# Final results of three query groups moved to GpSimd, with group 0's placed between two small roots, and the output stores put in a new order

## The chip, the cores and the metric

One Trainium2 chip, all 8 cores running the same program on different data. The metric is device time in microseconds (us) of the slowest core, as the median of several executions. A profile is one execution recorded by the hardware; its rows are those of the slowest core (core 1), with times counted from the start of that core's span. Engines are named as in the profile: PE (TensorE matmul), PEld (its weight loads), ACT (ScalarE), DVE (VectorE), POOL (GpSimd), SP (SyncE, which here issues DMAs). A letter q behind an engine's name is its instruction queue.

## The reference

One transformer-like block on x of shape (4, 384, 64, 64). The part the change touches is the feed-forward at the end, on tokens t of 384 channels:

```python
w_fc   = kron(c_fc_1, c_fc_2)       # (1536,32) x (1,12)
w_proj = kron(c_proj_1, c_proj_2)   # (32,1536) x (12,1)
t = t + gelu(layernorm(t) @ w_fc.T) @ w_proj.T
```

Because both weights are Kronecker products, the kernel folds each token's 384 normalised channels with c_fc_2 to 32 numbers `u`, multiplies up to 1536, applies gelu, multiplies down to 32 numbers `z`, and spreads these over 384 channels: `out[32 x 12] = t + z (outer) p2`. Ahead of it stand a normalisation, a single-head attention over 4096 positions and a projection, whose result is `xtok` before the last step.

## The kernel before

Each core takes one image and, of its 4096 positions, the queries of one half: 2048 tokens, as four groups of 512 (`NG = 4`), each of four tiles of 128 tokens (`TPC = 4`). A tile's result is 128 x 384 f32, 192 KB; a group's is 768 KB; a core writes 3 MB.

All engines run programs written out by hand, with semaphores between them. Phase a prepares, phase b is the attention, phase c the projection of groups 1 to 3 and the feed-forward of all four. In phase c:

- PE runs a loop over n = 0 to 50. Step n holds the up-projection `up(q, j)` with q, j = divmod(n, 12) (L752), for n < 48; after the lists `PRODUCTS_AT` and `LAST_TURN_AT`, some matmuls of `project` (L727) and transposes; at the steps in `RESULT_AT` one `result` (L785); at n = 6, 10, 14, ... one third of a `down` projection (L761, whose last is at n = 50); at the steps in `Z_TURN_AT` a `turn_z` (L771). `turn_u` (L739) comes ahead of a group's first `up`.
- ACT runs the gelus (L1035) in the same order, three PSUM banks behind PE, and `copy_z(q)` (L1042) once the last `down` of group q is finished. `z` of group 2 is copied behind gelu 39, that of group 3 behind gelu 47.
- DVE runs, for q = 1 to 3, four tiles of `residual` (L1399, L1404, with `tile_moments` L1412 and `fold_tile` L1419 and L1422 of the tile before), then `normalise` (its last step `cvar`, L1429), `copy_zt(q - 2)` (L1454) for q >= 2, and `split_u(q)` (L1437 to L1443); `copy_u(q - 1)` (L1449) stands behind the first residual of group q >= 2. Behind all this come its `results`.
- POOL computes one small root per group, `rstd_c` (L1618), which waits for `cvar` and for which `split_u` waits.

There are two ways to a final result. In one, PE turns `z` to tokens (`turn_z`), DVE copies that to `ztok` (`copy_zt`), and POOL spreads it (four multiplications, L1609, into `spread`) and adds (four additions, L1613). In the other, PE multiplies `z` with a prepared matrix (`result`) and DVE adds (L1461) from PSUM. Groups 0 and 1 go the first way, 2 and 3 the second (`RESULTS_POOL = 2`). POOL takes up groups 0 and 1 behind the fourth root and the last `split_u`. SP issues nine stores in a fixed order and waits ahead of each for the results it holds: group 0 whole; first half of group 2; the halves of group 1; second half of group 2; the four tiles of group 3 one by one.

Of the kernel before, what the change touches and what calls it, by code (L numbers as in the profile page):

```python
# [24 lines left out]
ALU = mybir.AluOpType  # L25
# [9 lines left out]
P = 128  # L35
# [5 lines left out]
NG = OWN // CH  # L41
TPC = CH // P
SKIP = C - PD
NT = N // P
DFF, DR, DB = 1536, 32, 12
# [56 lines left out]
assert sum(PRODUCTS_AHEAD) + sum(PRODUCTS_AT) == (NG - 1) * TPC * TERMS  # L102


DOWN_AFTER, Z_COPY_AFTER, Z_TURN_AT, LAST_TURN_AT = 6, 15, (19, 31), (6, 8, 10)
RESULT_AT = (43, 44, 49)

# [16 lines left out]

RESULTS_POOL = 2

# [10 lines left out]
def result_bank(q, t):  # L143
    return TILE_BANKS[((NG - 1 + q - RESULTS_POOL) * TPC + t) % len(TILE_BANKS)]


def u_bank(q):
    return Z_BANK if q == 0 else TURN_BANK
# [64 lines left out]
def build(nc, A):  # L213
    ctx = ExitStack()
    with ctx:
        def sb(name, shape, dt=F32):
            return ctx.enter_context(nc.sbuf_tensor(name, shape, dt))

        def sem(name):
            return ctx.enter_context(nc.semaphore(name))  # L220
# [82 lines left out]
        ztok = sb("ztok", [P, 2, TPC, DR])  # L303
# [20 lines left out]
        def bank16(b, dt):  # L324
            return ps[:, b, :].bitcast(dt)
# [113 lines left out]
        spread_pool = sem("spread_pool")  # L439
        out_dve = sem("out_dve")  # L440
        out_pool = sem("out_pool")
        stored = sem("stored")
# [6 lines left out]
        @block.sync  # L449
        def _(sp):  # L450

            sp.dma_start(raw_qkv[:, :], A["w_qkv"]).then_inc(qkv_loaded, 16)
            for t in range(TPC):
                sp.dma_start(xtok[:, 0, t, :], xtok_v[:, t, :]).then_inc(first_arrived[t], 16)
            for j in range(NCH):
                if j >= EARLY_CHANNELS:
                    sp.dma_start(xch[:, ds(j * CH, CH)], A["x"][:, ds(j * CH, CH)]).then_inc(x_arrived[j], 16)
                if j >= 1:
                    sp.dma_start(xtok[:, j, :, :], xtok_v[:, j * TPC:(j + 1) * TPC, :]).then_inc(x_arrived[j], 16)

            scale_loads = [
                (raw_f, A["c_fc_1"].rearrange("(p j) a -> p (j a)", p=P)),
                (wp_raw[:, :, :], A["w_proj_t"].rearrange("(k p) o -> p k o", p=P)),
            ]
            loads = [
                (bn_mean, A["bn2_m"].partition_broadcast(P)), (shift_row[:, :], A["bn2_b"].partition_broadcast(P)),
                (sum_parts[:, :], A["sum_parts"]), (p2_row[:, :], A["p2_row"].partition_broadcast(P)),
                (fold[:, :], A["c2_row"].partition_broadcast(P)),
                (fc_raw[0:DR, :], A["fc1_t"]), (fc_raw[DR:2 * DR, :], A["fc1_t"]), (fc_raw[2 * DR:3 * DR, :], A["fc1_t"]),
                (p1t[:, 0:JT // 2, :], A["proj1_t"][0:DFF // 2].rearrange("(j p) a -> p j a", p=P)),  # L470
                (p1t[:, JT // 2:, :], A["proj1_t"][DFF // 2:].rearrange("(j p) a -> p j a", p=P)),
            ]
            assert (len(scale_loads), len(scale_loads) + len(loads)) == (N_SCALE_LOADS, N_LOADS)
            with nc.allow_non_contiguous_dma(reason="small vectors, once"):
                sp.dma_start(bn2[:, 0, :], A["bn2_g"].rearrange("(k p) -> p k", p=P)).then_inc(bn2_loaded, 16)
                sp.dma_start(bn2[:, 1, :], A["bn2_v"].rearrange("(k p) -> p k", p=P)).then_inc(bn2_loaded, 16)
                for dst, src in scale_loads:
                    sp.dma_start(dst, src).then_inc(scales_loaded, 16)
                for dst, src in loads:
                    sp.dma_start(dst, src).then_inc(w_loaded, 16)  # L480


            def store(first, count):

                sp.dma_start(out_v[:, first:first + count, :], xtok[:, first // TPC, first % TPC:first % TPC + count, :]
                             ).then_inc(stored, 16)

            sp.wait_ge(out_pool, TPC)
            store(0, TPC)
            sp.wait_ge(out_dve, TPC // 2)  # L490
            store(2 * TPC, TPC // 2)
            sp.wait_ge(out_pool, TPC + TPC // 2)
            store(TPC, TPC // 2)
            sp.wait_ge(out_pool, 2 * TPC)
            store(TPC + TPC // 2, TPC // 2)
            sp.wait_ge(out_dve, TPC)
            store(2 * TPC + TPC // 2, TPC // 2)
            for t in range(TPC):
                sp.wait_ge(out_dve, TPC + t + 1)
                store((NG - 1) * TPC + t, 1)  # L500
            sp.wait_ge(stored, 16 * (5 + TPC))

        @block.tensor
        def _(pe):
# [270 lines left out]
            def result(n):  # L775

                q, t = RESULTS_POOL + n // TPC, n % TPC
                pe.wait_ge(z_copied, q + 1)
                if n == 0:
                    pe.wait_ge(p2_ready, 1)  # L780
                if n < len(TILE_BANKS):
                    pe.wait_ge(x1_ready, NG * TPC + n + 1 - len(TILE_BANKS))
                else:
                    pe.wait_ge(out_dve, n + 1 - len(TILE_BANKS))
                mm(ps[:, result_bank(q, t), 0:C], zs[q % 2][:, t * P:(t + 1) * P], p2_parts[:, :], start=True, stop=True  # L785
                   ).then_inc(result_ready, 1)

            def phase_c():
                products = chain(*(project(q) for q in range(1, NG)))
                for n in range(NG * JT + DOWN_AFTER + 9 - JT):  # L790
# [9 lines left out]
                    if n < len(PRODUCTS_AT):  # L800
                        for _ in range(PRODUCTS_AT[n]):
                            next(products)
                    if n in RESULT_AT:
                        result(RESULT_AT.index(n))
                    done, step = divmod(n - DOWN_AFTER, 4)
                    if step == 0 and 0 <= done < NG * JT // 4:
                        down(*divmod(done, JT // 4))
                    if n in Z_TURN_AT:
                        turn_z(Z_TURN_AT.index(n))
                for n in range(len(RESULT_AT), (NG - RESULTS_POOL) * TPC):  # L810
                    result(n)
# [301 lines left out]
        def _(v):  # L1113
# [332 lines left out]
            def copy_u(q):  # L1446

                v.wait_ge(ut_ready, q + 1)
                v.tensor_copy(uc[:, q % 2, :], bank16(u_bank(q), F16)[0:3 * DR, 0:CH]).then_inc(ut_copied, 1)  # L1449

            def copy_zt(q):

                v.wait_ge(zt_ready, q + 1)
                v.tensor_copy(ztok[:, q % 2, :, :].rearrange("p t a -> p (t a)"),  # L1454
                              ps[:, TURN_BANK, Z_AT:Z_AT + TPC * DR]).then_inc(zt_copied, 1)

            def results(q):

                for t in range(TPC):
                    v.wait_ge(result_ready, (q - RESULTS_POOL) * TPC + t + 1)  # L1460
                    v.tensor_tensor(xtok[:, q, t, :], ps[:, result_bank(q, t), 0:C], xtok[:, q, t, :],  # L1461
                                    ALU.add).then_inc(out_dve, 1)

            def phase_c():
                copy_u(0)
                for step in range(len(FINISH_AT)):
                    finish_group(NG - 1, step)
                for q in range(1, NG):
                    for t in range(TPC):
                        residual(q, t)  # L1470
                        if t == 0 and q >= 2:
                            copy_u(q - 1)
                    normalise(q)
                    if q >= 2:
                        copy_zt(q - 2)
                    split_u(q)
                copy_u(NG - 1)
                for q in range(RESULTS_POOL, NG):
                    results(q)

# [46 lines left out]
            maxima(7)  # L1527
            phase_b()
            phase_c()

        @block.gpsimd
        def _(g):
# [69 lines left out]
            def results(q):  # L1602

                g.wait_ge(zt_copied, q + 1)
                if q >= 1:

                    g.wait_ge(out_pool, q * TPC)
                for t in range(TPC):
                    g.tensor_tensor(spread[:, t, :].rearrange("p (a b) -> p a b", b=DB), p2_row[:, :].rearrange("p (a b) -> p a b", b=DB),  # L1609
                                    ztok[:, q, t, :].unsqueeze(2).to_broadcast([P, DR, DB]), ALU.mult).then_inc(spread_pool, 1)  # L1610
                for t in range(TPC):
                    g.wait_ge(spread_pool, q * TPC + t + 1)
                    g.tensor_tensor(xtok[:, q, t, :], spread[:, t, :], xtok[:, q, t, :], ALU.add).then_inc(out_pool, 1)  # L1613

            def rstd_c(q, s):

                g.wait_ge(c_var, q + 1)
                g.tensor_tensor(crstd[:, s, :], cvar[:, s, :], expo[:, 0:TPC], ALU.pow).then_inc(c_rstd, 1)  # L1618
# [48 lines left out]
            rstd_c(0, 0)  # L1667
            rstd_c(1, 1)
            rstd_c(2, 0)
            rstd_c(3, 1)  # L1670
            g.wait_ge(u_split, NG * 4)
            results(0)
            results(1)


# [46 lines left out]
```

## Time and profile before

| | |
|---|---|
| time, median of 3 runs | 269.39 us (269.34 to 269.57) |
| time of the profiled execution | 269.41 us |
| span of its slowest core (core 1) | 267.6 us |
| spans of the 8 cores | 264.6 to 267.6 us |
| busy share of the span: PE, ACT, DVE, POOL | 88%, 71%, 75%, 62% |

The time of an execution is longer than the slowest core's span by what lies around it, 1.81 us in the profiled one. The busy shares are means over stages that differ; the change lies in the last 35 us.

### The profile page before, as it was taken

How to read it: one execution, taken by the hardware profiler on the slowest of the kernel's cores; microseconds unless marked ns; L12 is line 12 of the kernel's file. 1: busy time of each engine (PE TensorE's matmuls, PEld its weight loads, DVE VectorE, ACT ScalarE, POOL GpSimd, SP SyncE). 2: the span in 40 equal slices, each digit the busy share in tenths (PEclk: the TensorE clock that was granted, in tenths of full speed). 3: DMA queues.
4: the chain of work that ended last, by engine and by line, in shares of the span. 5: the costliest groups of instructions: out<-in, count | busy, mean ns of one | idle time of the engine just before them, and what ended most of it. 6: DMA issues, size and time to landing. Idle time of an engine off the chain costs nothing.

```text
span 267.6 us, 5933 instructions; the slowest of 8 cores (264.6 to 267.6 us)
## 1 busy us (share of the span) xinstructions
PE 234.8 (88%) x2240; PEld 162.7 (61%) x2240; DVE 199.4 (75%) x543; ACT 189.8 (71%) x298; POOL 167.1 (62%) x140
## 2 busy tenths in 40 slices
PE   1257879899889999999999999997999999999891
PEld 0246536687756767777776787785689554443230
DVE  0894998978889978878888787873358898968141
ACT  2039473586879789989899898978755676668940
POOL 0057458674079779987989879896766001102990
PEclk9999999999999999999999999998999999999997
DMA  6999999000000000520003300025002400000057
GB/s 115 250 279 270 266 218 153 6 0 2 0 0 2 2 0 5 88 34 0 2 2 61 59 2 0 4 34 87 2 2 46 74 0 0 2 1 1 2 198 272
DMA packets 13710, 17.03 MB, mean 64 GB/s; under 512 B 3473, under 2 KB 12818, under 8 KB 13682
## 3 DMA queue, kind: packets, MB, share of 16 engines
q1 hardware_dynamic: 11056, 13.05, 19.3%
q0 software_dynamic: 2112, 3.15, 7.3%
q10 hardware_dynamic: 514, 0.46, 1.1%
q8 instruction: 18, 0.29, 0.5%
q14 instruction: 10, 0.08, 0.1%
HBM read 10.36 MB, written 3.15 MB: 50 GB/s over the span
## 4 chain that ended last, share of the span: by engine, by line
PE 71%; issue 7%; ACT 7%; DVE 6%; POOL 4%; DMA 2%; ACTq 0%; DVEq 0%; POOLq 0%
PE ps L727 9%; PE ps L620 9%; PE ps L567 7%; PE ps L655 6%; PE ps L653 6%; PE ps L657 5%; PE ps L650 5%; PE ps L604 5%; PE ps L761 4%; PE ps L752 4%; DMA ident<-in_ident 2%; PE ps L576 2%; PE ps L785 2%; PE ps L541 2%; ACT vq L922 2%
## 5 line engine op out<-in xcount | busy, mean ns | idle before, releaser
L1627 POOL TENSOR_TENSOR pool<-pool 128x1024 f16<-128x1024 f32 x46 | 99.8, 2193 | 19.1 <-ACT pool L997 18.8
L1286 DVE TENSOR_REDUCE mxp<-ps 128x1 f32<-128x512 f32 x96 | 64.4, 689 | 11.6 <-PE ps L567 9.9
L997 ACT ACTIVATE pool<-ps 128x1024 f32<-128x1024 f32 x56 | 56.9, 1031 | 1.8 <-PE ps L620 1.8
L993 ACT ACTIVATE pool<-ps 128x1024 f16<-128x1024 f32 x46 | 47.3, 1029 | 13.9 <-PE ps L620 13.9
L653 PE MATMUL ps<-vs,pool 128*128 128x97 f16 x368 | 53.2, 207 | 0.4 <-DVEq L1215 0.4
L655 PE MATMUL ps<-vs,pool 128*128 128x96 f16 x368 | 53.1, 208 | 0.0
L657 PE MATMUL ps<-vs,pool 128*128 128x97 f16 x368 | 53.1, 206 | 0.0
L1035 ACT ACTIVATE pool<-ps,gelu_scale 128x512 f32<-128x512 f32 x48 | 31.1, 690 | 13.1 <-PE ps L752 12.9
L655 PEld LDWEIGHTS ps<-vs,pool 128*128 128x128 f16 x368 | 35.9, 98 | 6.9 <-issue 0.2
L653 PEld LDWEIGHTS ps<-vs,pool 128*128 128x128 f16 x368 | 35.7, 97 | 6.0 <-issue 0.9
L567 PE MATMUL ps<-ks,qs 96*128 96x512 bf16 x96 | 36.5, 382 | 0.5 <-DVE mxp L1286 0.4
L620 PE MATMUL ps<-qs,ks 99*128 99x512 bf16 x112 | 33.7, 382 | 3.2 <-ACT pool L997 2.3
L657 PEld LDWEIGHTS ps<-vs,pool 128*128 128x128 f16 x368 | 36.4, 99 | 0.0
L1618 POOL TENSOR_TENSOR crstd<-cvar,expo 128x4 f32<-128x4 f32 x4 | 5.2, 1310 | 35.8 <-DVE cvar L1429 35.8
L1291 DVE TENSOR_REDUCE mxp<-ps 128x1 f32<-128x512 f32 x32 | 20.6, 685 | 7.3 <-PE ps L576 7.0
L650 PEld LDWEIGHTS ps<-vq,pool 128*128 128x128 f32 x160 | 20.5, 192 | 1.5
L650 PE MATMUL ps<-vq,pool 128*128 128x97 f32 x160 | 20.2, 272 | 0.0
L604 PEld LDWEIGHTS ps<-vq,pool 128*128 128x128 f32 x128 | 18.2, 206 | 1.2
L752 PE MATMUL ps<-uc,fc 96*128 96x512 f16 x48 | 17.1, 383 | 1.1 <-ACT pool L1035 0.6
L604 PE MATMUL ps<-vq,pool 128*128 128x97 f32 x128 | 17.8, 285 | 0.0
L1535 POOL TENSOR_TENSOR rstd<-var,expo 128x4 f32<-128x4 f32 x8 | 8.1, 1016 | 13.5 <-DVE var L1278 13.5
L1399 DVE SCALAR_TENSOR_TENSOR xtok<-ps,top,xtok 128x384 f32<-128x384 f32 x16 | 9.7, 608 | 8.8 <-PE ps L727 8.8
(181 smaller groups left out, 463.5 us busy)
## 6 DMA issues: line engine op xcount, KB each, us to landing
xtok<-in_xtok SPq DMA_DIRECT2D x7, 768.0 KB, 14.2
xtok<-shift_row POOLq DMA_DIRECT2D x4, 768.0 KB, 6.7
out<-xtok SPq DMA_DIRECT2D x4, 384.0 KB, 3.2
wide<-in_x SPq DMA_DIRECT2D x6, 192.0 KB, 14.0
xtok<-in_xtok SPq DMA_DIRECT2D x4, 192.0 KB, 6.2
out<-xtok SPq DMA_DIRECT2D x1, 768.0 KB, 3.8
out<-xtok SPq DMA_DIRECT2D x4, 192.0 KB, 3.0
wp_raw<-in_w_proj_t SPq DMA_DIRECT2D x1, 576.0 KB, 9.2
```

The lines of the kernel that those rows point to most:

```text
L567: mm(ps[:, MAX_BANKS[n % 2], :], qs[0:NSTK, ds(seg // 2 * CH + t * P, P)], ks[0:NSTK, c * CH:(c + 1) * CH], start=True, stop=True).then_in ...
L604: last = mm(acc_tile(0, t), early_p[:, kt % EARLY_RING, t * P:(t + 1) * P], full_values(kt), start=(kt == 0 and t == 0), stop=(kt == EARLY ...
L620: last = mm(ps[:, 2 * (i % 2) + h, :], ks[0:NROW, kt * P:(kt + 1) * P], qs[0:NROW, ds(g * CH, CH)], start=True, stop=True)
L650: last = mm(acc, p32[:, i % RING, at:at + P], full_values(kt), start=first, stop=final, skip_group_check=True)
L653: mm(acc, p_hi[:, i % RING, at:at + P], vs[:, kt, 0:PD + 1], start=first, stop=False, skip_group_check=True)
L655: mm(acc[:, 0:PD], p_hi[:, i % RING, at:at + P], vs[:, kt, VLO:VP], start=False, stop=False, skip_group_check=True)
L657: last = mm(acc, p_lo[:, i % RING, at:at + P], vs[:, kt, 0:PD + 1], start=False, stop=final, skip_group_check=True)
L993: act.activation(p_hi[:, i % RING, :].rearrange("p (h n) -> p h n", h=KPU), scores, ACT.Exp, scale=SCALE).then_inc(high_act, 1)
L997: act.activation(p32[:, i % RING, :].rearrange("p (h n) -> p h n", h=KPU), scores, ACT.Exp, scale=SCALE).then_inc(exp_done, 1)
L1035: act.activation(gel[:, j, :], ps[:, UP_BANKS[n % len(UP_BANKS)], :], ACT.Gelu, scale=gelu_scale[:, 0:1]).then_inc(g_ready, 1)
L1286: v.tensor_reduce(mxp[:, t, c:c + 1], ps[:, MAX_BANKS[n % 2], :], AX.X, ALU.max).then_inc(mx_free, 1)
L1627: g.tensor_tensor(p_lo[:, i % RING, :], p32[:, i % RING, :], p_hi[:, i % RING, :], ALU.subtract).then_inc(low_pool, 1)
```

## The change

Groups 0, 1 and 2 go to POOL, and group 3 alone to PE and DVE. POOL's results of group 0 stand between its third and its fourth root; those of groups 1 and 2 behind the last `split_u`. PE drops the four `result`s of group 2 and gets a third `turn_z`, at n = 44; the `result`s of group 3 all stand behind the loop. DVE gets a third `copy_zt` behind its last `copy_u`, with a wait for POOL's use of the same `ztok` slot, and loses four additions. SP issues seven stores in another order.

```diff
-DOWN_AFTER, Z_COPY_AFTER, Z_TURN_AT, LAST_TURN_AT = 6, 15, (19, 31), (6, 8, 10)
-RESULT_AT = (43, 44, 49)
+DOWN_AFTER, Z_COPY_AFTER, Z_TURN_AT, LAST_TURN_AT = 6, 15, (19, 31, 44), (6, 8, 10)
+RESULT_AT = ()
-RESULTS_POOL = 2
+RESULTS_POOL = 3
             sp.wait_ge(out_pool, TPC)
             store(0, TPC)
-            sp.wait_ge(out_dve, TPC // 2)
+            sp.wait_ge(out_pool, 2 * TPC)
+            store(TPC, TPC)
+            sp.wait_ge(out_dve, 1)
+            store((NG - 1) * TPC, 1)
+            sp.wait_ge(out_pool, 2 * TPC + TPC // 2)
             store(2 * TPC, TPC // 2)
-            sp.wait_ge(out_pool, TPC + TPC // 2)
-            store(TPC, TPC // 2)
-            sp.wait_ge(out_pool, 2 * TPC)
-            store(TPC + TPC // 2, TPC // 2)
+            sp.wait_ge(out_dve, 2)
+            store((NG - 1) * TPC + 1, 1)
             sp.wait_ge(out_dve, TPC)
+            store((NG - 1) * TPC + 2, TPC // 2)
+            sp.wait_ge(out_pool, 3 * TPC)
             store(2 * TPC + TPC // 2, TPC // 2)
-            for t in range(TPC):
-                sp.wait_ge(out_dve, TPC + t + 1)
-                store((NG - 1) * TPC + t, 1)
-            sp.wait_ge(stored, 16 * (5 + TPC))
+            sp.wait_ge(stored, 16 * 7)
...
             def copy_zt(q):
                 v.wait_ge(zt_ready, q + 1)
+                if q >= 2:
+                    v.wait_ge(spread_pool, (q - 1) * TPC)
...
                 copy_u(NG - 1)
+                copy_zt(NG - 2)
                 for q in range(RESULTS_POOL, NG):
                     results(q)
...
-                                    ztok[:, q, t, :].unsqueeze(2).to_broadcast([P, DR, DB]), ALU.mult).then_inc(spread_pool, 1)
+                                    ztok[:, q % 2, t, :].unsqueeze(2).to_broadcast([P, DR, DB]), ALU.mult).then_inc(spread_pool, 1)
...
             rstd_c(2, 0)
+            results(0)
             rstd_c(3, 1)
             g.wait_ge(u_split, NG * 4)
-            results(0)
             results(1)
+            results(2)
```

## Rows read from the trace of the kernel before

**Rows 1.** The page's first line.
```profile
span 267.6 us, 5933 instructions; the slowest of 8 cores (264.6 to 267.6 us)
```
**Rows 2.** The end by windows: stretch; its length and engines' busy times; PEclk, DMA share, GB/s.
```profile
262.00:262.50 0.50, 0.00 (x0) 0.00 (x0) 0.26 (x1) 0.00 (x0) 0.00 (x0) 1.00 0.18 68
...
263.00:266.50 3.50, 0.00 (x0) 0.00 (x0) 0.00 (x0) 0.00 (x0) 0.00 (x0) 0.60 1.03 370
266.50:267.00 0.50, 0.00 (x0) 0.00 (x0) 0.00 (x0) 0.00 (x0) 0.00 (x0) 0.50 0.41 145
```
**Rows 3.** Timeline of SP's store issues (start, length), two of nine.
```profile
261.52 0.37 SPq L485 DMA_DIRECT2D out<-xtok  x1
...
261.94 0.47 SPq L485 DMA_DIRECT2D out<-xtok  x1
```
**Rows 4.** Timeline of POOL, 225 to 268 us: start, length, what; idle time before.
```profile
232.06 1.31 POOL L1618 TENSOR_TENSOR crstd<-cvar,expo 128x4 f32<-128x4 f32 x1 [10.34 <-DVE cvar L1429]
244.89 1.31 POOL L1618 TENSOR_TENSOR crstd<-cvar,expo 128x4 f32<-128x4 f32 x1 [11.52 <-DVE cvar L1429]
247.20 3.25 POOL L1609 TENSOR_TENSOR pool<-p_row,ztok 128x384 f32<-128x384 f32 x4 [1.00 <-DVE us L1443]
...
254.42 3.25 POOL L1609 TENSOR_TENSOR pool<-p_row,ztok 128x384 f32<-128x384 f32 x4
257.63 3.87 POOL L1613 TENSOR_TENSOR xtok<-pool,xtok 128x384 f32<-128x384 f32 x4
```
**Rows 5.** Timeline of DVE over the same stretch.
```profile
233.27 0.29 DVE L1454 COPY ztok<-ps 128x128 f32<-128x128 f32 x1 [0.18 <-PE ps L771]
...
234.07 0.28 DVE L1443 TENSOR_TENSOR us<-uf,us 128x128 f16<-128x128 f32 x1
...
237.42 0.42 DVE L1449 COPY uc<-ps 96x512 f16<-96x512 f16 x1 [1.95 <-PE ps L739]
...
238.88 0.60 DVE L1419 SCALAR_TENSOR_TENSOR wide<-xtok,cmv,fold 128x384 f32<-128x384 f32 x1
...
241.10 0.60 DVE L1419 SCALAR_TENSOR_TENSOR wide<-xtok,cmv,fold 128x384 f32<-128x384 f32 x1
...
246.84 0.28 DVE L1443 TENSOR_TENSOR us<-uf,us 128x128 f16<-128x128 f32 x1
...
259.76 2.49 DVE L1461 TENSOR_TENSOR xtok<-ps,xtok 128x384 f32<-128x384 f32 x4 [0.23 <-PE ps L785]
```
**Rows 6.** The chain that ended last, where the last group's up-projection begins.
```profile
247.63 0.43 DVE uc L1449
```
**Rows 7.** Timelines of PE and ACT, 225 to 268 us.
```profile
244.38 0.98 PE L771 MATMUL ps<-sum_parts,wide 128*128 128x32 f32 x8
...
252.83 0.81 PE L785 MATMUL ps<-binv_row,wide 128*128 128x384 f32 x2
253.48 0.38 PE L752 MATMUL ps<-uc,fc 96*128 96x512 f16 x1
253.69 0.81 PE L785 MATMUL ps<-binv_row,wide 128*128 128x384 f32 x2
...
256.29 0.69 ACT L1035 ACTIVATE pool<-ps,gelu_scale 128x512 f32<-128x512 f32 x1 [0.27 <-PE ps L752]
```
**Rows 8.** Timelines of POOL and DVE, 70 to 80 us; last, line L1461: duration min/median/max.
```profile
73.26 2.37 POOL L1592 TENSOR_TENSOR xm_lo<-skip,xm_hi 128x1152 f16<-128x1152 f32 x1 [9.58 <-ACT xm_hi L944]
...
74.36 1.68 DVE L1202 TENSOR_TENSOR xm_hi<-xm_hi,binv_row 128x384 f32<-128x384 f32 x1
76.07 0.56 DVE L1204 TENSOR_TENSOR shift_row<-shift_row,xm_hi 128x384 f32<-128x384 f32 x1
...
L1461 DVE TENSOR_TENSOR xtok<-ps,xtok x8: 557/558/558, 253.7 to 261.7; 128x384 f32<-128x384 f32 x8
```
**Rows 9.** Windows of PE: busy time, PEclk, DMA share, GB/s.
```profile
183.00:186.00 3.00, 1.79 (x25) 0.87 0.29 46
186.00:189.00 3.00, 3.00 (x18) 0.56 0.00 0
```

## The prediction, made before the changed kernel was run

> **What bounds the kernel now.** I read the end first and go backwards. The windows of the last 6 us [rows 2] show all compute engines done by 262.5 while the DMA share stays at 1.0 and 370 GB/s until 266.7: the kernel ends on a backlog of stores, not on arithmetic. Bytes start at about 262.41 (68 GB/s over half a microsecond is 34 KB, or 0.09 us at 370 GB/s, so 262.50 - 0.09) and end at 266.70 (72 KB past 266.50). What drains there is the store issued at 261.52 and the five behind it [rows 3]: by the code the second halves of groups 1 and 2 and the four tiles of group 3, 8 tiles of 192 KB, 1.573 MB; at 370 GB/s that is 4.25 us, which fits 262.41 to 266.66. So three numbers describe the end: 0.89 us from issue to first byte (261.52 to 262.41), 4.25 us of bytes, and 0.9 us from the last byte to the span's end at 267.6 [rows 1, 2].
>
> Why does half of the output leave only then? POOL. It takes up its eight tiles at 247.20, behind the last `split_u`, and finishes at 257.63 + 3.87 = 261.50 [rows 4]; SP's fixed order holds everything else behind that. Ahead of it POOL mostly idles: 10.34 and 11.52 us before its third and fourth root [rows 4].
>
> The second bound lies earlier. The last `split_u` ends at 246.84 + 0.28 = 247.12 [rows 5], POOL starts at 247.20 [rows 4], and the chain passes over DVE's copy of the last `u` at 247.63 [rows 6] into the last up-projections. DVE works without a gap from 237.42 to there, while the same copy had to wait 1.95 us for PE [rows 5]. So a delay of DVE after 237.4 moves everything behind it, one for one; one ahead of it is swallowed up to 1.95 us.
>
> **The change part by part.**
>
> *POOL's group 0 early.* The third root ends at 233.37 [rows 4], `ztok` is there at 233.56 [rows 5], so POOL starts at about 233.64. A group costs 7.1 us (3.21 from 254.42 to 257.63, then 3.87) [rows 4]: it ends at 240.7 undisturbed. The fourth root waits behind it but is wanted at 244.89 [rows 4], 4.2 us later: cost nothing. Group 0's store then leaves near 241, with no other transfer to meet.
>
> *What this meets on DVE.* These 7.1 us now run beside group 3's residual chain. Rows 8 show what can happen: POOL's addition ran from 73.26 to 75.63; DVE's L1202, a `tensor_tensor` with both inputs in SBUF, was issued at 74.36 and took 1.68 us, ending 0.41 us after POOL's, where its twin L1204 took 0.56. It waited out the POOL instruction. DVE's additions with one input in PSUM do not: all eight L1461 took 557 to 558 ns beside a busy POOL [rows 8]. In group 3's chain the large instruction with two SBUF inputs is `fold_tile`'s L1419, at 238.88 and 241.10 [rows 5]; POOL's additions (0.97 us each) fill 236.9 to 240.7, and later if POOL itself has to wait. A hit costs the rest of the addition less 0.15 (0.56 - 0.41): 0 to 0.82 us. One hit is likely, the second only if POOL has slipped past 241.1, and after a late first hit it falls mostly beyond POOL's end. Bounds for the sum: 0 and 1.64. I take one hit at about its middle, 0.45 us. L1443 at 234.07 [rows 5] also has two SBUF inputs and waits for the first multiplication (about 0.25 us), but ahead of the 1.95 us cover: nothing.
>
> The Trainium skill (SBUF — State Buffer, "Who interferes with whom") states the wait as a lock taken for a whole instruction, and adds that DVE's copies and casts can contend too, when they run in a mode that takes both ports. By that, the two casts of `split_u` would wait as well; what that makes of the time is the third case below. Where they don't, its sum is mine.
>
> *PE and ACT.* Between the up-projections at n = 43 and 47 PE drops two `result`s and gets one `turn_z`; the one at n = 49 and the one behind the loop stood in waits for ACT. A `result` pushes the next `up` back by 0.65 us (252.83 to 253.48), a turn by 0.81 (its record, 0.98, ends about 0.17 after the next instruction starts, as the `result`'s 0.81 does) [rows 7]. PE saves 1.30 - 0.81 = 0.49. The last gelu started at 256.29 behind a wait for PE of 0.27 [rows 7] and two similar ones before it, so ACT can follow: I take 0.48; bounds 0.27 (only that last wait) and 0.65. The last `copy_z` and group 3's results come earlier by as much: DVE's first addition at 259.76 - 0.48 = 259.28, done at 259.84, the fourth at 261.77, each plus the 0.45 above.
>
> *POOL's groups 1 and 2.* They start at 247.20 as groups 0 and 1 did. The third turn runs behind `up` 44, 253.05 to 254.03; the copy ends at about 254.36 (0.29 [rows 5]), and POOL is free for its second group at 254.42 as before [rows 4]. Even; POOL ends at 261.5 again. A lateness here is covered, because its last store now stands last: its turn on the DMA comes at 263.95, so POOL could end 1.5 us later. The wait that `copy_zt` gets (POOL's four multiplications of group 0) is met near 237; queued behind it on DVE is only group 3's first addition, five microseconds later. The four dropped additions on DVE ran in idle time: nothing.
>
> *The stores.* At 259.87 SP issues group 3's first tile; then come half of group 2, a tile, two tiles, half of group 2: 8 tiles, 1.573 MB again. Issues follow at 0.42 us [rows 3], each ready 0.89 later, against 0.53 us of bytes per tile. The tightest is the pair of tiles: issued 261.80, ready 262.69, its turn at 262.89. So the bytes run unbroken from 260.76 to 265.01, and the span ends at 265.9.
>
> **Sum**, on the profiled execution: the last 1.573 MB start at 260.76 in place of 262.41, a gain of 1.65; less 0.45 for the hit, 1.2 us. The span becomes 266.4, the time 269.41 - 1.2 = 268.2. The profiled execution stands 0.02 over the median, so this is 268.2 for the median too.
>
> **The cases.**
>
> 1. *One wait, as above:* 268.2, by its size from 267.8 to 268.7. For it: rows 8, and an L1419 that falls where POOL adds. Chance 0.62.
> 2. *No wait:* DVE issues just ahead of a POOL instruction, and POOL does the waiting. 269.41 - 1.65 = 267.8, 267.6 with the whole 0.65 of PE. 0.17.
> 3. *Waits pile up:* both L1419 wait in full, 1.64; the casts of `split_u` too, which by three multiplications and their own times puts L1443 at about 236.5 and group 3's first statistics 0.2 past 237.42. 268.9 to 269.6: the gain is eaten. 0.13, of which 0.04 still faster by over 0.2%.
> 4. *Slower, the clock:* PE now idles twice for 0.7 us between the last `up` and the results of group 3, where `result`s stood. Behind a stretch in which PE was busy for 1.79 of 3 us, this trace shows a granted clock of 0.56, near the lower level of 1.2 GHz, with PE then busy throughout [rows 9]. If it fell here, group 3's results, 0.64 apart (2.49 for four [rows 5]), would come at 1.28: the last 2.6 us later, at 264.8; two stores of 1.06 us of bytes behind it give 264.8 + 0.9 + 2.1 + 0.9 = 268.7 and a time of 270.5, or 271.5 with the last `down` slowed as well. It decides from 1.4 us of delay, two of four results. Against it: the gaps are short. 0.06.
> 5. *Slower, the fourth root:* `split_u` waits for a root that stands behind POOL's group 0. It needs POOL to run past 244.8 and then 1.2 us more, 12.4 us for work of 7.1. 0.02.
>
> Faster by over 0.2% (0.54 us, about what a measurement of this kernel can tell from no change): 0.62 + 0.17 + 0.04 = 0.83; within: 0.09; slower: 0.06 + 0.02 = 0.08. For 8 in 10 the range takes in cases 1 and 2 and the lower part of 3: 267.5 to 269.0.
>
> **What would show it.** The stores: seven issues, the first near 241, then no idle DMA from 0.9 us behind group 3's first addition to the end, at 370 GB/s, over about 4.25 us. The hit: L1419 with a maximum of 0.7 to 1.4 us in group 3 where all were 0.6, and POOL's additions beside it lengthened. The end of the last `split_u` moved from 247.12 by just that. The gelus behind group 3's second `down` with shorter waits for PE. The forecast fails if `fold_tile` waits more than once, if the DMA idles between the last stores, or if PE's clock falls ahead of group 3's results.

## The result, and the profile after

The changed kernel took 268.42 us (median of 5, 267.68 to 268.66) against 269.57 for the one before on the same chip: a ratio of 0.9955, with an interval of 0.9940 to 0.9971. That is 1.2 us less (0.8 to 1.6). Forecast were 1.2 us and 268.2, with a range of 267.5 to 269.0. Ratios, here and below, are to the kernel before on the same chip and leave out the few executions in which half of the chip ran slow at a lower clock; the medians count them, so that a time and its ratio can differ by 0.2 us.

In the profiled execution the slowest core is now core 3. The page's first line stands against [rows 1]:

```profile
span 266.9 us, 5934 instructions; the slowest of 8 cores (263.4 to 266.9 us)
```

POOL's timeline, against [rows 4] (line numbers have moved by a few: L1622 is the root, L1613 the multiplications, L1617 the additions):

```profile
232.20 1.30 POOL L1622 TENSOR_TENSOR crstd<-cvar,expo 128x4 f32<-128x4 f32 x1 [10.34 <-DVE cvar L1430]
233.77 3.30 POOL L1613 TENSOR_TENSOR pool<-p_row,ztok 128x384 f32<-128x384 f32 x4 [0.27 <-DVE ztok L1457]
237.03 4.19 POOL L1617 TENSOR_TENSOR xtok<-pool,xtok 128x384 f32<-128x384 f32 x4
245.76 1.32 POOL L1622 TENSOR_TENSOR crstd<-cvar,expo 128x4 f32<-128x4 f32 x1 [4.55 <-DVE cvar L1430]
248.09 3.25 POOL L1613 TENSOR_TENSOR pool<-p_row,ztok 128x384 f32<-128x384 f32 x4 [1.00 <-DVE us L1444]
251.29 3.86 POOL L1617 TENSOR_TENSOR xtok<-pool,xtok 128x384 f32<-128x384 f32 x4
255.32 3.25 POOL L1613 TENSOR_TENSOR pool<-p_row,ztok 128x384 f32<-128x384 f32 x4 [0.17 <-DVE ztok L1457]
258.53 3.85 POOL L1617 TENSOR_TENSOR xtok<-pool,xtok 128x384 f32<-128x384 f32 x4
```

Group 0 now fills part of the idle time ahead of the fourth root, which still finds POOL idle for 4.55 us. Its additions take 4.19 us where those of group 1 take 3.86: they lose 0.33 us to something. DVE's timeline over the same time, against [rows 5], shows to what:

```profile
233.93 0.77 DVE L1441 CAST us<-uf 128x128 f16<-128x128 f32 x1
234.62 0.88 DVE L1442 CAST us<-uf 128x128 f16<-128x128 f32 x1
235.42 0.94 DVE L1444 TENSOR_TENSOR us<-uf,us 128x128 f16<-128x128 f32 x1
...
237.56 0.42 DVE L1450 COPY uc<-ps 96x512 f16<-96x512 f16 x1
...
239.01 1.34 DVE L1420 SCALAR_TENSOR_TENSOR wide<-xtok,cmv,fold 128x384 f32<-128x384 f32 x1
...
241.98 0.60 DVE L1420 SCALAR_TENSOR_TENSOR wide<-xtok,cmv,fold 128x384 f32<-128x384 f32 x1
...
247.72 0.28 DVE L1444 TENSOR_TENSOR us<-uf,us 128x128 f16<-128x128 f32 x1
248.52 0.42 DVE L1450 COPY uc<-ps 96x512 f16<-96x512 f16 x1 [0.52 <-PE ps L740]
254.95 0.29 DVE L1457 COPY ztok<-ps 128x128 f32<-128x128 f32 x1 [6.01 <-PE ps L772]
260.18 2.49 DVE L1464 TENSOR_TENSOR xtok<-ps,xtok 128x384 f32<-128x384 f32 x4 [4.93 <-PE ps L786]
```

`split_u` of group 2 meets POOL's multiplications: 0.77, 0.88 and 0.94 us, where in group 3 the last of them takes 0.28. The idle time of 1.95 us ahead of the `u` copy [rows 5] is gone; the copy is issued 5.36 us behind the start of the third root, as before (237.56 - 232.20 and 237.42 - 232.06). Then the first `fold_tile` (L1420 now) takes 1.34 us in place of 0.60. That is the meeting, once, for 0.74 us, and so it is on all eight cores (maxima of 1.34 to 1.35).

The end, against [rows 2], in the windows of the last bytes:

```profile
261.00:261.50 0.50, 0.50 (x3) 0.33 (x2) 0.41 (x2) 0.00 (x0) 0.50 (x2) 1.00 0.00 0
261.50:262.00 0.50, 0.50 (x2) 0.00 (x0) 0.50 (x1) 0.00 (x0) 0.50 (x1) 1.00 0.75 255
262.00:265.50 3.50, 0.08 (x1) 0.00 (x0) 0.59 (x2) 0.00 (x0) 0.38 (x1) 1.00 1.02 368
265.50:266.00 0.50, 0.00 (x0) 0.00 (x0) 0.00 (x0) 0.00 (x0) 0.00 (x0) 1.00 0.86 307
```

And against [rows 3], SP's issue of group 3's first tile, from which these bytes run:

```profile
260.76 0.35 SPq L485 DMA_DIRECT2D out<-xtok  x1
```

Bytes start at 261.66 (255 GB/s over half a microsecond is 0.34 us at 370), 0.90 behind the issue at 260.76, and run unbroken to 265.9: 4.3 us, and 1.0 more to the span's end.

Where did the time come from? Piece by piece, before and after:

| piece | before (core 1) | after (core 3) | gain |
|---|---|---|---|
| start to third root | 232.06 | 232.20 | -0.14 |
| third root to end of last `split_u` | 15.06 | 15.80 | -0.74 |
| to DVE's first addition for group 3 | 12.64 | 12.18 | 0.46 |
| from there to the span's end | 7.84 | 6.72 | 1.12 |

The last three make 0.84 in this pair of executions, the medians 1.2; the first piece, which no edit in this document touches, runs from 231.6 to 233.7 us over the nine profiles.

### The profile page after: what moved, and what is told of

It is laid out like the page before. It is cut to its first block, busy times and chain, and to the rows that moved or that the text cites. A ratio compares the mean times of both kernels' runs of the same rounds, so it can differ in the third digit from the quotient of the medians.

```text
span 266.9 us, 5934 instructions; the slowest of 8 cores (263.4 to 266.9 us)
## 1 busy us (share of the span) xinstructions
PE 233.0 (87%) x2240; PEld 162.6 (61%) x2240; DVE 200.2 (75%) x540; ACT 189.9 (71%) x298; POOL 174.5 (65%) x148
## 4 chain that ended last, share of the span: by engine, by line
PE 68%; DVE 9%; issue 8%; ACT 7%; POOL 4%; DMA 2%; ACTq 0%; POOLq 0%; DVEq 0%
PE ps L621 9%; PE ps L728 8%; PE ps L568 7%; PE ps L656 6%; PE ps L654 6%; PE ps L658 5%; PE ps L651 5%; PE ps L605 5%; PE ps L762 3%; PE ps L753 3%; PE ps L577 2%; DMA ident<-in_ident 2%; PE ps L542 2%; ACT vq L923 2%; PE ps L596 2%
## 5 line engine op out<-in xcount | busy, mean ns | idle before, releaser
L568 PE MATMUL ps<-ks,qs 96*128 96x512 bf16 x96 | 36.5, 382 | 0.5 <-DVE mxp L1287 0.4
L1622 POOL TENSOR_TENSOR crstd<-cvar,expo 128x4 f32<-128x4 f32 x4 | 5.2, 1312 | 28.9 <-DVE cvar L1430 28.9
L651 PEld LDWEIGHTS ps<-vq,pool 128*128 128x128 f32 x160 | 20.5, 192 | 1.5
L651 PE MATMUL ps<-vq,pool 128*128 128x97 f32 x160 | 20.2, 272 | 0.0
L605 PEld LDWEIGHTS ps<-vq,pool 128*128 128x128 f32 x128 | 19.2, 216 | 1.5 <-issue 0.3
L605 PE MATMUL ps<-vq,pool 128*128 128x97 f32 x128 | 18.8, 296 | 0.0
L577 PE MATMUL ps<-ks,qs 96*128 96x512 bf16 x32 | 14.2, 512 | 2.2 <-DVE mxp L1292 1.9
```

Source lines behind the costliest of these rows:

```text
L568: mm(ps[:, MAX_BANKS[n % 2], :], qs[0:NSTK, ds(seg // 2 * CH + t * P, P)], ks[0:NSTK, c * CH:(c + 1) * CH], start=True, stop=True).then_in ...
L605: last = mm(acc_tile(0, t), early_p[:, kt % EARLY_RING, t * P:(t + 1) * P], full_values(kt), start=(kt == 0 and t == 0), stop=(kt == EARLY ...
L651: last = mm(acc, p32[:, i % RING, at:at + P], full_values(kt), start=first, stop=final, skip_group_check=True)
```

## Experiments

The theory is that of the forecast: the kernel ends on a backlog of stores, so that the time is set by when the last 1.6 MB may start; group 0's place on POOL sets it free, and the price is one DVE instruction that waits out a POOL instruction. The rivals: the gain comes from PE's dropped `result`s; or from the order of stores; or the price is something other than that wait.

**POOL's additions kept out of `fold_tile`'s way.** The changed kernel, with

```diff
                 for t in range(TPC):
                     g.wait_ge(spread_pool, q * TPC + t + 1)
+                    if q == 0 and t >= 2:
+                        g.wait_ge(centred, (NG - 1) * TPC + t - 1)
```

> The changed kernel, with two waits more on POOL: its third and fourth addition of group 0 wait until DVE's first and second fold_tile of group 3 (L1420) are done. Theory (DVE's instruction with two SBUF inputs waits out the POOL instruction that it meets): POOL no longer adds when the first L1420 is issued, all of them take 0.60 us, the last split_u comes 0.74 us earlier, and so does the end: about 0.7 us under the changed kernel, 267.7. Rival (the 0.74 us come from something else that runs at the time, or from POOL's and DVE's sharing SBUF by the byte): the same additions still run inside the same chain, the delay is spread, not gone, and the time stays within 0.2 us of the changed kernel.

Measured: 267.86 us, ratio to before 0.9925 (0.9908 to 0.9943), 0.8 us under the changed kernel by the ratios (0.2 to 1.4 with their intervals combined). POOL's timeline shows the third root, two additions, a gap, and the third addition:

```profile
232.37 1.30 POOL L1624 TENSOR_TENSOR crstd<-cvar,expo 128x4 f32<-128x4 f32 x1 [10.34 <-DVE cvar L1430]
...
237.20 1.95 POOL L1619 TENSOR_TENSOR xtok<-pool,xtok 128x384 f32<-128x384 f32 x2
239.93 1.00 POOL L1619 TENSOR_TENSOR xtok<-pool,xtok 128x384 f32<-128x384 f32 x1 [0.78 <-DVE wide L1420]
```

DVE's shows the first two `fold_tile`s of group 3, the first of them in that gap, and the end of the last `split_u`:

```profile
239.19 0.60 DVE L1420 SCALAR_TENSOR_TENSOR wide<-xtok,cmv,fold 128x384 f32<-128x384 f32 x1
...
241.41 0.60 DVE L1420 SCALAR_TENSOR_TENSOR wide<-xtok,cmv,fold 128x384 f32<-128x384 f32 x1
...
247.16 0.28 DVE L1444 TENSOR_TENSOR us<-uf,us 128x128 f16<-128x128 f32 x1
```

The same additions, now in the gaps: all `fold_tile`s take 0.60 to 0.62 us, on all eight cores, and from the third root to the end of the last `split_u` it takes 15.07 us again (232.37 to 247.44; 15.06 in the kernel before, 15.80 in the changed one). The 0.74 us is back: the delay was the meeting itself.

**One long addition.** The changed kernel, with

```diff
+                if q == 0:
+                    g.wait_ge(spread_pool, TPC)
+                    g.tensor_tensor(xtok[:, 0, :, :], spread[:, :, :], xtok[:, 0, :, :], ALU.add).then_inc(out_pool, TPC)
+                    return
                 for t in range(TPC):
```

> The changed kernel, with POOL's four additions of group 0 (128x384) as one instruction of 128x1536. Theory (the whole instruction is waited out): it runs from 237.0 to 240.7 or 240.9 in the changed kernel's time, the first L1420 of group 3 is issued at 239.0 and ends 0.4 behind it: 2.0 to 2.3 us in place of 1.34, and the end comes 0.7 to 1.0 us later than the changed kernel's, 269.1 to 269.4. Rival (POOL and DVE share by the byte or the element): the same bytes pass at the same rate, L1420 stays near 1.3 us and the time within 0.2 us of the changed kernel.

Measured: 270.78 us, ratio 1.0034 (1.0020 to 1.0048): 2.1 us over the changed kernel by the ratios, more than twice what was expected. The wait itself is as forecast. POOL's long addition in its timeline:

```profile
238.73 3.44 POOL L1617 TENSOR_TENSOR xtok<-pool,xtok 128x1536 f32<-128x1536 f32 x1
```

And DVE's `fold_tile` in its own:

```profile
240.53 2.06 DVE L1420 SCALAR_TENSOR_TENSOR wide<-xtok,cmv,fold 128x384 f32<-128x384 f32 x1
```

DVE's instruction ends at 242.59, 0.42 behind POOL's 242.17: the number of [rows 8] (0.41) again, though POOL's instruction is 3.6 times as long as a single addition. So a whole instruction is waited out, and sharing by the byte is excluded. But that explains 0.72 us. The rest shows on PE, in its timeline:

```profile
250.29 0.42 PE L740 MATMUL ps<-ident_h,us 128*96 128x128 f16 x4 [1.31 <-DVE us L1444]
251.23 0.87 PE L753 MATMUL ps<-uc,fc 96*128 96x512 f16 x3 [0.52 <-DVE uc L1450]
```

And in its windows (busy time; PEclk, DMA share, GB/s):

```profile
249.00:252.00 3.00, 1.19 (x7) 0.98 0.02 5
252.00:255.00 3.00, 3.00 (x12) 0.50 0.00 0
```

PE waited 1.31 us for the late `split_u` and 0.52 for the `u` copy, and then its granted clock stood at half, 1.2 GHz, for 3 us. In the changed kernel the same two waits were 0.60 and 0.52 us, and the clock stayed at 1.00. DVE's timeline has the `u` copy and the additions for group 3:

```profile
250.75 0.42 DVE L1450 COPY uc<-ps 96x512 f16<-96x512 f16 x1 [0.52 <-PE ps L740]
...
263.55 2.49 DVE L1464 TENSOR_TENSOR xtok<-ps,xtok 128x384 f32<-128x384 f32 x4 [4.93 <-PE ps L786]
```

From the copy to the first addition it took 12.80 us (250.75 to 263.55); in the changed kernel 11.66 (248.52 to 260.18). The two prices, 0.72 and 1.14, make 1.9 of the 2.1 us.

**The same with PE kept busy.** Eight matmuls more, on data that is there anyway, ahead of the last `turn_u`:

```diff
                     if j == 0 and q < NG:
+                        if q == NG - 1:
+                            pe.wait_ge(x1_ready, NG * TPC)
+                            for _ in range(8):
+                                mm(ps[:, TILE_BANKS[0], 0:C], xc[1][:, 0, 0, 0:P], wp_hi[:, 0, :], start=True, stop=True)
                         turn_u(q)
```

> The kernel with POOL's four additions of group 0 as one long instruction, and on PE eight more matmuls (128x384 f16 into a PSUM bank that nobody reads until it is overwritten), 1.3 us of work placed where PE otherwise waits for the last split_u. In the long-addition run PE idled there for 1.31 us, the granted clock was then 0.50 over 252 to 255, and the stretch from the copy of the last u to DVE's first final addition took 12.8 us where the changed kernel takes 11.7. Theory (that 1.1 us is the clock's fall behind the longer idle time): with PE busy the clock stays at 1.00, the stretch is 11.7 again, and the time comes 1.0 to 1.2 us under the long-addition run, a ratio to before of 0.999. Rival (the long wait shifts ACT, DVE or POOL against each other and that costs the 1.1 us): the stretch stays at 12.8 and the time at the long-addition run's.

Measured: 269.02 us, ratio 0.9984 (0.9971 to 0.9996), against 1.0034 without the matmuls: 1.3 us less, with 1.47 us of matmuls more on PE. The matmuls in PE's timeline:

```profile
247.22 1.47 PE L797 MATMUL ps<-wp_hi,fc_raw 128*128 128x384 f16 x8
```

The first `fold_tile` of group 3 (its wait is as long as before), the `u` copy and the additions for group 3 in DVE's:

```profile
238.94 2.05 DVE L1424 SCALAR_TENSOR_TENSOR wide<-xtok,cmv,fold 128x384 f32<-128x384 f32 x1
...
249.16 0.42 DVE L1454 COPY uc<-ps 96x512 f16<-96x512 f16 x1 [0.52 <-PE ps L740]
...
260.81 2.49 DVE L1468 TENSOR_TENSOR xtok<-ps,xtok 128x384 f32<-128x384 f32 x4 [4.93 <-PE ps L786]
```

And PE's windows (busy time; PEclk, DMA share, GB/s) over the stretch where the clock had stood at half, which begins 1.6 us earlier in this execution:

```profile
249.00:252.00 3.00, 2.48 (x17) 1.00 0.02 5
252.00:255.00 3.00, 2.61 (x17) 1.00 0.00 0
```

The stretch is 11.65 us again (249.16 to 260.81), the clock 1.00. The second half of the long addition's price was the clock.

**Group 0 early, and nothing else of the change.** The kernel before, with

```diff
             rstd_c(2, 0)
+            results(0)
             rstd_c(3, 1)
             g.wait_ge(u_split, NG * 4)
-            results(0)
             results(1)
```

> The kernel before with one part of the change alone: POOL's results of group 0 between its third and fourth root. Results of groups 2 and 3 stay with PE and DVE, and the nine stores keep their order. Theory (the end is the backlog of stores behind POOL's last result): POOL ends 7.2 us earlier, at 254.3 plus the 0.74 of the meeting with DVE. Ahead of the last 2 us only the second half of group 2 and the tiles of group 3 are left, and the last tile leaves right behind its addition at 262.26 + 0.74 = 263.0: span 263.0 + 0.03 + 0.89 + 0.53 + 0.9 = 265.35, 2.2 us under before, 267.3, and about 1.1 us under the changed kernel. Rival (the gain comes from group 2's leaving PE, which lets the gelus run ahead by 0.48 us, and from the new order of stores): nothing of that is in here, and the time is before's plus 0.74, 270.3.

Measured: 267.36 us, ratio 0.9910 (0.9893 to 0.9927): 2.4 us under before, twice the gain of the whole change. POOL's last additions in its timeline:

```profile
250.97 3.88 POOL L1613 TENSOR_TENSOR xtok<-pool,xtok 128x384 f32<-128x384 f32 x4
```

DVE's last four:

```profile
260.33 2.49 DVE L1461 TENSOR_TENSOR xtok<-ps,xtok 128x384 f32<-128x384 f32 x4 [0.23 <-PE ps L785]
```

And the windows of the last bytes:

```profile
261.00:261.50 0.50, 0.50 (x3) 0.26 (x2) 0.50 (x1) 0.00 (x0) 0.00 (x0) 1.00 0.93 338
261.50:264.00 2.50, 0.73 (x3) 0.12 (x1) 1.16 (x3) 0.00 (x0) 0.00 (x0) 1.00 1.03 367
264.00:264.50 0.50, 0.00 (x0) 0.00 (x0) 0.00 (x0) 0.00 (x0) 0.00 (x0) 1.00 0.52 188
```

POOL is through at 254.85; the last bytes leave at 264.25, 1.4 us behind the last addition (262.82), about what one tile needs. There is hardly a backlog left: six tiles, from 261.04 (338 GB/s over half a microsecond is 0.46 us at 370), where the changed kernel has eight to send from 261.66.

**The change without its early group 0.** The changed kernel, with `results(0)` back behind `g.wait_ge(u_split, NG * 4)`.

> The changed kernel with POOL's results of group 0 back behind the last split_u, so that all three groups stand there. Theory (POOL's end sets the backlog): POOL works without a break from 247.2 for 3 x 7.2 us to 268.7, and the last half group's store ends 0.03 + 0.89 + 1.06 + 0.9 later: span 271.6, 4 us over before, 273.5. Rival (PE's dropped results and the order of stores carry the gain): as the changed kernel without the meeting of POOL and DVE, 267.7.

Measured: 274.46 us, ratio 1.0168 (1.0145 to 1.0192), 4.5 us over before. POOL's last additions in its timeline:

```profile
265.45 3.84 POOL L1617 TENSOR_TENSOR xtok<-pool,xtok 128x384 f32<-128x384 f32 x4
```

The windows of the last bytes:

```profile
268.00:268.50 0.50, 0.00 (x0) 0.00 (x0) 0.00 (x0) 0.00 (x0) 0.50 (x2) 0.50 0.37 135
268.50:272.00 3.50, 0.00 (x0) 0.00 (x0) 0.00 (x0) 0.00 (x0) 0.79 (x1) 0.50 1.02 366
```

Half a microsecond more than the 4 expected: I had counted one half group behind POOL's end, but three tiles of group 3 stand in SP's order behind the first half of group 2, which POOL finishes near 267.4. Seven tiles, 3.7 us, drain from 268.3. The backlog again; PE's relief is in this kernel too and gains nothing here. The run is also a control for the meeting on DVE: with POOL idle at that time, the three instructions of `split_u` take 0.23, 0.22 and 0.28 us again and every `fold_tile` of group 3 0.60 or 0.61.

**The order of stores alone.** The kernel before, with

```diff
             sp.wait_ge(out_pool, TPC + TPC // 2)
             store(TPC, TPC // 2)
-            sp.wait_ge(out_pool, 2 * TPC)
-            store(TPC + TPC // 2, TPC // 2)
             sp.wait_ge(out_dve, TPC)
             store(2 * TPC + TPC // 2, TPC // 2)
             for t in range(TPC):
+                if t == 2:
+                    sp.wait_ge(out_pool, 2 * TPC)
+                    store(TPC + TPC // 2, TPC // 2)
                 sp.wait_ge(out_dve, TPC + t + 1)
                 store((NG - 1) * TPC + t, 1)
```

> The kernel before with another order of its last six stores and nothing else: the second half of group 2 (its fourth addition ends at 259.54) and the first two tiles of group 3 (260.3, 261.0) no longer stand behind the second half of group 1, which POOL finishes at 261.50; that one goes between the second and third tile of group 3. Theory (the end is a backlog, bytes that could have left earlier): from the first half of group 1, issued at 259.61, the DMA runs unbroken over 10 tiles, 5.3 us from 260.5 to 265.8, and the span ends 0.9 later at 266.7: 0.9 us under before, 268.7. Rival (the end hangs on POOL's last result and a fixed time behind it, so that only POOL's shorter work counts): POOL ends where it did, and the time is before's within 0.2 us.

Measured: 268.61 us, ratio 0.9965 (0.9952 to 0.9977): 0.9 us from moving one store in a list. The windows:

```profile
260.00:260.50 0.50, 0.50 (x3) 0.27 (x2) 0.50 (x1) 0.00 (x0) 0.50 (x2) 1.00 0.85 301
...
261.00:265.00 4.00, 0.23 (x1) 0.00 (x0) 0.73 (x2) 0.00 (x0) 0.05 (x1) 0.80 1.03 365
265.00:265.50 0.50, 0.00 (x0) 0.00 (x0) 0.00 (x0) 0.00 (x0) 0.00 (x0) 0.50 0.93 338
```

The bytes run from 260.1 to 265.5 without the gap in [rows 2] around 262. POOL's work is untouched here and the time moved all the same, so this run's rival is out: the order of stores is a cause of its own. This order is not the changed kernel's, though, and the run does not say what that one is worth.

**Both causes, without PE's relief.** Group 0 early in the kernel before, and the two waits of the first experiment.

> The kernel before with group 0's results between POOL's third and fourth root (as in the run of that part alone) and POOL's third and fourth addition waiting for DVE's first and second fold_tile of group 3. Theory (two causes that add: the backlog gone, the meeting of POOL and DVE avoided): all fold_tile instructions at 0.60 us, the last tile's addition at 262.26, span 262.26 + 0.03 + 0.89 + 0.53 + 0.9 = 264.6, 3 us under before, 266.6, and 0.7 under the run without the waits. Rival (the gated additions only move the delay, or the end hangs on something that both kernels share): the time of the run without the waits, 267.4.

Measured: 266.41 us, ratio 0.9881 (0.9860 to 0.9902), 3.2 us under before: the fastest of all. The page's first line:

```profile
span 265.5 us, 5934 instructions; the slowest of 8 cores (261.2 to 265.5 us)
```

The first `fold_tile` of group 3 and the last additions in DVE's timeline:

```profile
239.78 0.60 DVE L1419 SCALAR_TENSOR_TENSOR wide<-xtok,cmv,fold 128x384 f32<-128x384 f32 x1
...
260.68 2.49 DVE L1461 TENSOR_TENSOR xtok<-ps,xtok 128x384 f32<-128x384 f32 x4 [0.23 <-PE ps L785]
```

The last addition ends at 263.17 and the span 2.33 us later; one tile's way out was expected to take 0.03 + 0.89 + 0.53 + 0.9 = 2.35. The addition ends 0.9 us later than expected because the whole stage does so in this execution, the slowest of the five: its third root begins at 232.97, against 232.06 in [rows 4].

## Why the prediction was right, point by point

- **The end is a backlog of stores.** Right, and shown from three sides: the order alone moves the time (-0.9), seven tiles that can begin only at 268.3 end the kernel late (+4.5), and with almost none left the end follows the last addition by one tile. The forecast's three numbers held: 0.89 us to the first byte (0.90 now), 4.25 of bytes (4.3), 0.9 to the end (1.0).
- **PE and ACT 0.48 earlier.** Measured: 0.46. The other traces bear it out: from the end of the last `split_u` to the first addition for group 3 it takes 12.17 to 12.18 us in the four traces where PE has dropped group 2's results and its clock stays up, and 12.64 to 12.65 in the four where it has not. It counts only because group 3's first result starts the last bytes.
- **One wait of `fold_tile`.** The mechanism was right, as the first two experiments show; the size was off. 0.45 stood for 0.74, within its bounds of 0 and 0.82. POOL's third addition must have begun (237.03 and two of 0.96) just ahead of the `fold_tile` at 239.01, so nearly all of it was waited out. The second `fold_tile` met nothing, as expected. What delayed DVE there moved the last `split_u` one for one, as forecast (15.06 to 15.80).
- **`split_u` of group 2 covered.** Right with 0.07 us to spare, which is luck. The sum priced only L1443 there; waiting casts stood in the third case, where they ended 0.2 us past the cover. They did wait. The Trainium skill (SBUF — State Buffer, "Who interferes with whom") says that a copy or cast can contend when it runs in a mode that takes both ports. The trace agrees that these casts contend, 0.77 and 0.88 us where the same two take 0.23 and 0.22 with POOL idle; in which mode they ran no run shows. The three together used all of the 1.95 us: DVE was through with group 3's first statistics at 237.49, 0.07 ahead of the copy.
- **The fourth root, POOL's later groups, the third turn.** Hidden, as costed. The root found POOL idle; POOL took up group 2 at 255.32, 0.17 after it was free.
- **The clock.** It did not fall ahead of group 3's results in the changed kernel (1.00 in the windows of its end). That it can, and the price, the long addition showed: 1.1 us for a fall behind 1.3 and 0.5 us of waiting, though ahead of the last up-projections rather than where I put it.
- **The sum.** That the median came out at just the 1.2 us of the forecast is partly luck. With the wait at its measured size the sum is 1.65 - 0.74 = 0.9, which is what the pieces give (0.84); both lie within the interval of 0.8 to 1.6.
- **What the forecast missed** without being wrong in its number: it named SP's order as part of the bound, and then took the change's pieces as one. Their worth differs in sign. Group 0's early place alone gives 2.4 us; the rest of the change on top of it, group 2 to POOL with its new stores, takes 1.2 of that back, although it gives PE 0.46. It hands POOL the last results of the kernel again, and with them a backlog (eight tiles from 261.66 in place of six from 261.04). The runs with the two waits repeat the difference: 266.41 us at a ratio of 0.9881 without the rest of the change, 267.86 at 0.9925 with it. How it divides between group 2's move and the new order of stores no run shows.

PE's relief was not tried alone; its share is read from the pieces of the traces. The 0.84 of the pieces against the median's 1.2 is within what the untouched first piece varies, and was not followed further.

## What to carry to other kernels

When the DMA share is at 1.0 after the last compute instruction, count the bytes that are still to go and ask of each store what it stood behind: an order written for one schedule can hold finished data back behind an engine that finishes last. Work moved into another engine's idle time is free only where the instructions beside it do not meet; put its instructions into the gaps by a wait on the neighbour's own progress, and keep them short, since in these runs a meeting cost nearly all that was left of the instruction met. Price a change's parts one by one, for a part with a loss can ride on a part with a gain.

## What the runs showed of the hardware that was not expected

DVE casts of 128x128 from f32 to f16 with one input in SBUF wait for a POOL `tensor_tensor` (0.77 and 0.88 us for 0.23 and 0.22), while additions with one input in PSUM do not (0.56 throughout). POOL pays as well: 0.33 us over four additions. And a wait of 1.31 us and one of 0.52 on PE were followed by half its clock, about 3 us long, on all eight cores, 1.1 us of loss; with 1.47 us of matmuls without use in the longer wait the clock stayed up and the loss was gone.
